# Two stages of a fused two-layer kernel: half of GpSimd's sums moved to VectorE, and column sums made by TensorE

## Chip, cores and metric

One core of one Trainium2 chip runs the whole program in one launch. The metric is the device time in microseconds of that core, from the start of the program to its end. All data is float32 except where said.

## The reference, cut to what matters

Two "metaformer" layers work on an image `x` of shape (4, 56, 56, 128): batch 4, 56 rows, 56 columns, 128 channels. Layer 0 is a 7x7 neighbourhood attention and a spectral filter of the token sequence (causal convolution with 16 filters for "plus" and "minus", then expert matrices). Layer 1 is a message layer and a recurrence over all 3136 tokens. The two stages that the change touches are the last step of the spectral filter (the inverse transform back to time) and the message layer:

```python
# layer 0, second half: the kernel does this convolution by transforms of its own
U_plus = jnp.fft.irfft(Vf[None, :, :, None] * Uf_p[:, :, None, :], n=n, axis=1)[:, :sl]
...
# layer 1, first half: inputs is the layer norm of x over the channels
message_m = jnp.sum(inputs, axis=2)            # sum over the columns of each image row
message_k = jnp.sum(inputs, axis=1)            # sum over the rows of each image column
z_self = jnp.einsum('bmkd,hd->bmkh', inputs, Wself)
z_m = jnp.einsum('bmd,hd->bmh', message_m, Wm)[:, :, None, :]
z_k = jnp.einsum('bkd,hd->bkh', message_k, Wk)[:, None, :, :]
return z_self + z_m + z_k
...
# layer 1, second half
Wx = batch_norm(x_norm @ W.T); yt = sigmoid(wx_t + yt @ V.T)   # 3136 steps, one after the other
```

## The kernel before, in words

The image stands in SBUF as `X`, 128 channels on the partitions and 4 x 3136 tokens on the free axis; `N` is a second buffer of this shape for its norm. The kernel is written by hand with one instruction stream for each engine and semaphores between them; each engine works in program order, so an instruction that waits holds up everything behind it on its engine. `B` is 4 (images), `T` is 3136 (tokens of an image), `CH` is 448 (a chunk of tokens, 8 image rows), `CPI` is 7 (chunks of an image). There are 8 PSUM banks of 512 float32 columns.

The program goes through stages in this order: attention, forward transform, filter loop over chunks of frequencies, **inverse**, a layer norm (`norm(2)`), **messages**, a second layer norm (`norm(3)`), a product with statistics, and the recurrence (3136 steps in which TensorE and ScalarE take turns, with filler products on TensorE in between).

**Inverse.** Sixteen parts `n` (4 images by 4 phases). For each, SyncE loads `y_in[n % 2]` (L392) from DRAM; it may load part `n` when both sums of part `n - 2` are done (semaphores `y_gapped` and `y_summed`). VectorE adds the two halves of `y_in` into one half of `y_half` (`sums_of`, L1366), and GpSimd subtracts them into the other (L522, `y_gapped`). `fold` then makes `y_w` with four VectorE instructions (L1380 to L1383), TensorE multiplies it with `untable` into two banks (L822), ScalarE scales each bank into `back` (L1057), and VectorE adds it to `X` (L1397). VectorE's order in each turn of the loop is: `sums_of(n + 1)`, `fold(n + 1)`, the two additions of part `n`. `X` itself comes back from DRAM by four loads put in after parts 1, 2, 5 and 9 (`x_again`, L382).

**Messages.** For each image `b`, VectorE takes the row sums (L1405) and the column sums (L1406) of `N`; TensorE multiplies them with `Wm` and `Wk` into bank 7 (L835, L836), ScalarE copies the result into `lines` (L1064, `lines_kept`), TensorE multiplies the 7 chunks of `N` with `Wself` into banks 0 to 6 (L841), and VectorE adds each bank to `X` (L1422). GpSimd spreads `lines` over the image, into `N` (L528), once all 7 chunks of the image are multiplied; VectorE adds that to `X` in one instruction (`add_lines`, L1413), one image later than the banks.

Of the kernel before, what the change touches and what calls it, by code (L numbers as in the profile page):

```python
# [104 lines left out]
def build(nc, x, qkv_w, qkv_b, rpb, proj_w, proj_b, sigma, phi, M_u, M_plus, M_minus, log_w, gumbel,  # L105
          Wself, Wm, Wk, Wr, Vr, gamma, beta, out):
    with ExitStack() as ctx:
# [3 lines left out]
        def sem(name):  # L111
            return ctx.enter_context(nc.semaphore(name))
# [31 lines left out]
        ar16 = sb("ar16", [C, 2], F16)  # L144
        sums = sb("sums", [C, 2, B, H])
        stats = sb("stats", [C, NCH, 6])
# [109 lines left out]
        untable_loaded = sem("untable_loaded"); x_back = [sem(f"x_back{b}") for b in range(B)]  # L256
        y_loaded = [sem("y_loaded0"), sem("y_loaded1")]; y_gapped = sem("y_gapped"); y_summed = sem("y_summed"); inv_scaled = sem("inv_scaled"); w_made = sem("w_made"); inv_mm = sem("inv_mm"); inv_added = sem("inv_added")
        sums_done = sem("sums_done"); msg_mm = sem("msg_mm"); msg_added = sem("msg_added")
        lines_mm = sem("lines_mm"); lines_kept = sem("lines_kept"); lines_spread = sem("lines_spread")
        lines_added = sem("lines_added")  # L260
# [13 lines left out]
        def _(sp):  # L274
# [111 lines left out]
            for n in range(LPH * B):  # L386
                if n >= 2:
                    sp.wait_ge(y_gapped, n - 1)
                    sp.wait_ge(y_summed, n - 1)
                b, t = n // LPH, n % LPH  # L390
                row = (t * B + b) * 2
                sp.dma_start(y_in[:, n % 2].rearrange("i r k c e -> i r (k c) e"),  # L392
                             y_d.ap()[row:row + 2].rearrange("r (n i) e -> i r n e", i=FR)).then_inc(y_loaded[n % 2], 16)
                if n in (1, 2, 5, 9):
                    x_again((1, 2, 5, 9).index(n))
# [11 lines left out]
        def _(pool):  # L407
# [108 lines left out]

            for n in range(LPH * B):
                pool.wait_ge(y_loaded[n % 2], 16 * (n // 2 + 1))
                if n >= 2:
                    pool.wait_ge(w_made, n - 1)  # L520
                y = y_in[:, n % 2].rearrange("i r (h k) c e -> i r h (k c e)", h=2)
                pool.tensor_tensor(y_half[:, n % 2, 1].rearrange("i r k n -> i r (k n)"), y[:, :, 0], y[:, :, 1], ALU.subtract  # L522
                                   ).then_inc(y_gapped, 1)

            for b in range(B):
                pool.wait_ge(msg_mm, CPI * b + CPI)
                pool.wait_ge(lines_kept, b + 1)
                pool.tensor_tensor(N[:, b * T:(b + 1) * T].rearrange("p (h w) -> p h w", h=H),  # L528
                                   lines[:, b, 0:H].unsqueeze(2).broadcast_to([C, H, W]),
                                   lines[:, b, H:H + W].unsqueeze(1).broadcast_to([C, H, W]),  # L530
                                   ALU.add).then_inc(lines_spread, 1)
# [12 lines left out]
        def _(pe):  # L544
# [286 lines left out]
            for b in range(B):  # L831
                pe.wait_ge(sums_done, 2 * b + 2)
                if b:
                    pe.wait_ge(lines_kept, b)
                pe.matmul(bank[7][:, 0:H], WT[:, WM, :], sums[:, 0, b, :], start=True, stop=True)  # L835
                pe.matmul(bank[7][:, H:H + W], WT[:, WK_, :], sums[:, 1, b, :], start=True, stop=True  # L836
                          ).then_inc(lines_mm, 1)
                if b:
                    pe.wait_ge(msg_added, CPI * b)
                for r in range(CPI):  # L840
                    pe.matmul(bank[r][:, 0:CH], WT[:, WSELF, :], N[:, b * T + r * CH:b * T + (r + 1) * CH],  # L841
                              start=True, stop=True).then_inc(msg_mm, 1)
# [57 lines left out]
        def _(act):  # L900
# [160 lines left out]

            for b in range(B):
                act.wait_ge(lines_mm, b + 1)
                act.copy(lines[:, b, :], bank[7][:, 0:H + W]).then_inc(lines_kept, 1)  # L1064
            norm(3, 1)
# [26 lines left out]
        def _(dve):  # L1092
# [269 lines left out]
            def sums_of(n):  # L1362

                dve.wait_ge(y_loaded[n % 2], 16 * (n // 2 + 1))
                y = y_in[:, n % 2].rearrange("i r (h k) c e -> i r h (k c e)", h=2)
                dve.tensor_tensor(y_half[:, n % 2, 0].rearrange("i r k n -> i r (k n)"), y[:, :, 0], y[:, :, 1], ALU.add  # L1366
                                  ).then_inc(y_summed, 1)

            def fold(n):

                dve.wait_ge(y_gapped, n + 1)
                dve.wait_ge(y_summed, n + 1)
# [30 lines left out]

            def line_sums(b):
                dve.tensor_reduce(sums[:, 0, b, :], grid[:, b], AX.X, ALU.add).then_inc(sums_done, 1)  # L1405
                dve.tensor_reduce(sums[:, 1, b, :], grid[:, b].rearrange("p h w -> p w h"), AX.X,  # L1406
                                  ALU.add).then_inc(sums_done, 1)

# [5 lines left out]

            line_sums(0)
            for b in range(B):
                if b + 1 < B:
                    line_sums(b + 1)
                for r in range(CPI):
# [71 lines left out]
```

## Time and profile before

| what | value |
|---|---|
| median of 3 runs | 3717.17 us |
| lowest and highest run | 3715.25 and 3722.0 us |
| profiled execution, own time | 3718.61 us |
| its span on the trace | 3716.7 us |
| inverse, first sum to start of `norm(2)` | 1642.75 to 1770.26 us |
| messages, end of `norm(2)` to start of `norm(3)` | 1835.6 to 1907.4 us |
| recurrence | 2013 us to the end |

Times in the rows are microseconds from the start of the span, unless marked ns. PE is TensorE's matmuls, PEld its weight loads, DVE is VectorE, ACT is ScalarE, POOL is GpSimd and SP is SyncE. L822 is line 822 of the kernel. A float32 product shows as two records. A row of the timeline may hold several instructions that follow one another (x64).

### The profile page before, as it was taken

Reading aid. Unit: us, or ns where it says so; the run is one execution under the profiler, and the core shown is the slowest. Engines: PE = TensorE matmul, PEld = TensorE weight load, DVE = VectorE, ACT = ScalarE, POOL = GpSimd, SP = SyncE. Lnnn points to the kernel's source line nnn. Section 1 sums busy time; section 2 is a strip of 40 time slices with the busy share of each in tenths; the row PEclk is TensorE's granted clock in tenths of the full one; section 3 lists DMA queues with packets and bytes.
Section 4 is the critical chain, followed back from the end, with each engine's and each line's share of the span. In section 5 each row is a group of like instructions: output and inputs, shape, how many; then the busy total and the mean of one; then the engine's idle time right before and its main releaser. Section 6 shows DMA issues by size and latency. Waiting matters only on the chain.

```text
span 3716.7 us, 165832 instructions
## 1 busy us (share of the span) xinstructions
PE 3284.6 (88%) x68813; PEld 1797.1 (48%) x68813; DVE 1516.6 (41%) x3464; ACT 1568.5 (42%) x5664; POOL 622.7 (17%) x754
## 2 busy tenths in 40 slices
PE   5999999987799999978777888888888888888888
PEld 3455555534588888868323333333333333333333
DVE  4766676685677777759884000000000000000000
ACT  3566575632466666632214333333333333333333
POOL 1011010125644444433010000000000000000000
PEclk8999999998799999989888999999999999999999
DMA  5000000035222222244000000000000000000000
GB/s 98 6 9 13 20 2 19 8 117 164 75 41 41 41 41 41 41 112 130 0 0 2 4 4 4 4 4 4 4 4 4 4 4 4 4 4 4 4 4 5
DMA packets 191635, 101.59 MB, mean 27 GB/s; under 512 B 127793, under 2 KB 179445, under 8 KB 189119
## 3 DMA queue, kind: packets, MB, share of 16 engines
q1 hardware_dynamic: 188584, 85.96, 9.8%
q0 software_dynamic: 2896, 13.64, 1.0%
q8 instruction: 89, 1.46, 0.2%
q14 instruction: 66, 0.53, 0.0%
HBM read 56.67 MB, written 42.14 MB: 27 GB/s over the span
## 4 chain that ended last, share of the span: by engine, by line
PE 29%; ACT 15%; issue 6%; DVE 3%; DVEq 0%; ACTq 0%; POOL 0%; POOLq 0%
PE bank L875 24%; ACT WORK L1081 14%; PE bank L580 1%; PE bank L859 1%; PE bank L867 1%; PE bank L595 1%; DVE N L1148 1%; PE bank L852 0%; DVE sums L1406 0%; PE bank L586 0%; DVE sums L1405 0%; DVE X L1422 0%; PE bank L822 0%; ACT A L1070 0%; DVE N L1159 0%
## 5 line engine op out<-in xcount | busy, mean ns | idle before, releaser
L884 PE MATMUL bank<-spread_w 128*32 128x512 f16 x11656 | 1157.4, 377 | 0.0
L875 PEld LDWEIGHTS bank<-WORK,WT 128*32 128x32 f32 x25088 | 494.7, 108 | 1120.7 <-ACT WORK L1081 1117.7
L1081 ACT ACTIVATE WORK<-bank 128x4 f32<-128x4 f32 x3136 | 542.9, 173 | 1156.3 <-PE bank L875 1156.3
L875 PE MATMUL bank<-WORK,WT 128*32 128x4 f32 x25088 | 770.0, 183 | 184.7 <-ACT WORK L1081 9.4
L1452 DVE COPY WORK<-bank 112x128 f32<-112x128 f32 x112 | 32.7, 292 | 1622.6 <-PE bank L867 1622.6
L1352 DVE COPY G<-bank 128x512 f32<-128x512 f32 x784 | 496.0, 685 | 162.5 <-PE bank L767 98.5
L1029 ACT COPY G<-bank 128x512 f32<-128x512 f32 x784 | 418.8, 594 | 229.6 <-PE bank L767 148.4
L789 PE MATMUL bank<-G,E 128*32 128x128 f32 x12544 | 406.7, 276 | 3.2 <-issue 3.2
L538 POOL TENSOR_TENSOR WORK<-X,WORK 128x112 f32<-128x112 f32 x112 | 53.3, 476 | 1758.5 <-ACT WORK L1081 1758.5
L884 PEld LDWEIGHTS bank<-spread_w 128*32 128x32 f16 x11656 | 347.6, 99 | 0.0
L789 PEld LDWEIGHTS bank<-G,E 128*32 128x32 f32 x12544 | 327.9, 110 | 24.3 <-issue 4.4
L767 PE MATMUL bank<-V_c,M_st 54*128 54x64 f16 x9408 | 183.2, 192 | 15.4 <-POOL V_c L481 14.4
L767 PEld LDWEIGHTS bank<-V_c,M_st 54*128 54x128 f16 x9408 | 159.7, 95 | 55.7 <-issue 54.8
L450 POOL TENSOR_TENSOR WORK<-A,unit 128x280 f32<-128x280 f32 x112 | 73.0, 653 | 589.2 <-PE bank L645 377.4
L636 PE MATMUL bank<-A 32*112 32x280 f32 x896 | 164.4, 445 | 6.8
L1227 DVE COPY WORK<-bank 120x448 f32<-120x448 f32 x224 | 129.7, 619 | 65.2 <-PE bank L658 64.3
L595 PE MATMUL bank<-SIDE,spread_w 128*128 128x448 f32 x224 | 108.1, 613 | 30.2 <-DVE SIDE L1153 28.4
L954 ACT ACTIVATE A<-A,WORK 112x280 f32<-112x280 f32 x224 | 116.4, 521 | 39.0 <-DVE WORK L1199 39.0
L954 ACT ACTIVATE WORK<-WORK 112x280 f32<-112x280 f32 x224 | 116.4, 521 | 38.9 <-DVE WORK L1199 38.9
L822 PE MATMUL bank<-untable,y_w 98*128 98x196 f32 x512 | 99.6, 359 | 35.1 <-DVE y_w L1383 34.8
L745 PE MATMUL bank<-table,xt 98*128 98x392 f32 x256 | 98.3, 538 | 32.1 <-DVE halves L1254 32.1
L923 ACT ACTIVATE SIDE<-N 128x448 f32 (+1 forms) x112 | 61.2, 577 | 146.0 <-DVE N L1148 145.8
(209 smaller groups left out, 3533.1 us busy)
## 6 DMA issues: line engine op xcount, KB each, us to landing
u_freq_d<-u_f POOLq DMA_DIRECT2D x16, 784.0 KB, 4.6
u_in<-u_freq_d SPq DMA_DIRECT2D x49, 256.0 KB, 2.9
y_freq_d<-y_out SPq DMA_DIRECT2D x196, 64.0 KB, 1.6
y_in<-y_freq_d SPq DMA_DIRECT2D x16, 784.0 KB
out_dram<-WORK SPq DMA_DIRECT2D x448, 14.0 KB
A<-in_x_dram SPq DMA_DIRECT2D x4, 1568.0 KB, 21.4
x_parked_d<-X SPq DMA_DIRECT2D x4, 1568.0 KB, 5.9
X<-x_parked_d SPq DMA_DIRECT2D x4, 1568.0 KB, 10.3
```

The costliest lines, as they stand in the source:

```text
L595: pe.matmul(bank[5 + u % 3][:, 0:CH], spread_w[:, u, :], S2[:, 1, :], start=True, stop=True).then_inc(ln_spread, 1)
L636: pe.matmul(bank[i % 3][0:TP, 0:NK], qT[p, t, :], kpad[p, r0:r0 + KR, c0:c0 + KC], start=True, stop=True).then_inc(qk_mm, 1)
L767: mm = pe.matmul(bank[3 * par + LANE[k]][:, 2 * PART * x:2 * PART * (x + 1)], M_st[rows, E_BLOCK * k + x, :], V_c[s][rows, par].rearrange( ...
L789: mm = pe.matmul(bank[6 + s][32 * j:32 * j + 32, g * C:(g + 1) * C], left.rearrange("p m b n -> p (m b n)"), G[s][:, l % 2 * 2 + l // 2, 4 ...
L822: mm = pe.matmul(bank[2 * (n % 2) + h][:, (p % 2) * QUART:(p % 2 + 1) * QUART], y_w[:, n % 2, p, r, c * C:(c + 1) * C], untable[:, c, p, r ...
L875: mm = pe.matmul(bank[s][o:o + C // 4, B * t:B * t + B], WT[:, WV_R, o:o + C // 4], prev, start=False, stop=True, skip_group_check=True)
L884: pe.matmul(bank[6][o:o + C // 4, :], filler[:, o:o + C // 4], filler[:, 0:512], start=True, stop=True, skip_group_check=True)
L954: last = act.activation(logits[s][:, h, :], logits[s][:, h, :], ACT.Exp, bias=aneg[:, 4 * s + h:4 * s + h + 1], accum_out=aden[:, q % 2, t ...
L1029: act.copy(o[:, :, E_BLOCK * k:E_BLOCK * k + n], bank[LANE[k]][:, :].rearrange("p (e n) -> p n e", e=n)).then_inc(g_kept_a, 1)
L1081: act.activation(ys[:, s, B * t:B * t + B], bank[s][:, B * t:B * t + B], ACT.Sigmoid).then_inc(y_ready, 1)
L1227: dve.tensor_copy(probsT[0:120, s, c, :], bank[3 + c][0:120, 0:CH]).then_inc(p_kept_v, 1)
L1352: dve.tensor_copy(o[:, :, E_BLOCK * k + at:E_BLOCK * k + at + n], bank[3 + LANE[k]][:, :].rearrange("p (e n) -> p n e", e=n)).then_inc(g_k ...
```

## The change

In the inverse, VectorE now does both halves: `sums_of` issues the addition and, right behind it, the subtraction; GpSimd's loop and the semaphore `y_gapped` are gone, so `fold` and the load of `y_in` wait for VectorE alone.

In the messages, the order of sum and product is turned round for the columns. TensorE multiplies all 7 chunks of `N` with `Wk`, accumulating them in the first 448 columns of bank 7. A chunk is 8 image rows, so what stands there afterwards is 8 partial rows by 56 columns, and VectorE sums the 8 with one reduction that reads the bank with a stride (`column_lines`). The row sums stay on VectorE (`row_sums`) and their product with `Wm` goes into columns 448 to 503 of the same bank. ScalarE's copy of bank 7 is gone: VectorE copies the 56 row values as well, and signals `cols_kept` in place of `lines_kept`. VectorE's order is now `row_sums(0)`, and then for each image: `column_lines(b)`, `row_sums(b + 1)`, the seven additions of the banks, `add_lines(b - 1)`.

```diff
--- before.py
+++ after.py
@@ -142,7 +142,7 @@
         nrm = sb("nrm", [C, 24])
         parity = sb("parity", [C, 2])
         ar16 = sb("ar16", [C, 2], F16)
-        sums = sb("sums", [C, 2, B, H])
+        sums = sb("sums", [C, B, H])
         stats = sb("stats", [C, NCH, 6])
         bn = sb("bn", [C, 8])
         unit = sb("unit", [C, 1])
@@ -254,9 +254,9 @@
         formed_a = sem("formed_a"); formed_v = sem("formed_v"); g_kept_a = sem("g_kept_a"); g_kept_v = sem("g_kept_v")
         applied = sem("applied"); y_kept = sem("y_kept"); y_stored = [sem("y_stored0"), sem("y_stored1")]
         untable_loaded = sem("untable_loaded"); x_back = [sem(f"x_back{b}") for b in range(B)]
-        y_loaded = [sem("y_loaded0"), sem("y_loaded1")]; y_gapped = sem("y_gapped"); y_summed = sem("y_summed"); inv_scaled = sem("inv_scaled"); w_made = sem("w_made"); inv_mm = sem("inv_mm"); inv_added = sem("inv_added")
-        sums_done = sem("sums_done"); msg_mm = sem("msg_mm"); msg_added = sem("msg_added")
-        lines_mm = sem("lines_mm"); lines_kept = sem("lines_kept"); lines_spread = sem("lines_spread")
+        y_loaded = [sem("y_loaded0"), sem("y_loaded1")]; y_summed = sem("y_summed"); inv_scaled = sem("inv_scaled"); w_made = sem("w_made"); inv_mm = sem("inv_mm"); inv_added = sem("inv_added")
+        sums_done = sem("sums_done"); cols_kept = sem("cols_kept"); msg_mm = sem("msg_mm"); msg_added = sem("msg_added")
+        lines_mm = sem("lines_mm"); lines_spread = sem("lines_spread")
         lines_added = sem("lines_added")
         wx_mm = sem("wx_mm"); wx_stats = sem("wx_stats"); wx_kept = sem("wx_kept"); bn_step = sem("bn_step")
         wx_normed = sem("wx_normed"); wx_placed = sem("wx_placed")
@@ -385,7 +385,6 @@
             sp.wait_ge(y_stored[1], 64 * (CHUNKS // 2))
             for n in range(LPH * B):
                 if n >= 2:
-                    sp.wait_ge(y_gapped, n - 1)
                     sp.wait_ge(y_summed, n - 1)
                 b, t = n // LPH, n % LPH
                 row = (t * B + b) * 2
@@ -514,17 +513,9 @@
             cut_filters(CHUNKS - 1, 0)
             windows(CHUNKS - 1, 0)
 
-            for n in range(LPH * B):
-                pool.wait_ge(y_loaded[n % 2], 16 * (n // 2 + 1))
-                if n >= 2:
-                    pool.wait_ge(w_made, n - 1)
-                y = y_in[:, n % 2].rearrange("i r (h k) c e -> i r h (k c e)", h=2)
-                pool.tensor_tensor(y_half[:, n % 2, 1].rearrange("i r k n -> i r (k n)"), y[:, :, 0], y[:, :, 1], ALU.subtract
-                                   ).then_inc(y_gapped, 1)
-
             for b in range(B):
                 pool.wait_ge(msg_mm, CPI * b + CPI)
-                pool.wait_ge(lines_kept, b + 1)
+                pool.wait_ge(cols_kept, b + 1)
                 pool.tensor_tensor(N[:, b * T:(b + 1) * T].rearrange("p (h w) -> p h w", h=H),
                                    lines[:, b, 0:H].unsqueeze(2).broadcast_to([C, H, W]),
                                    lines[:, b, H:H + W].unsqueeze(1).broadcast_to([C, H, W]),
@@ -829,11 +820,13 @@
             norm(2)
             pe.wait_ge(ln_out, ONE + 3 * NCH)
             for b in range(B):
-                pe.wait_ge(sums_done, 2 * b + 2)
                 if b:
-                    pe.wait_ge(lines_kept, b)
-                pe.matmul(bank[7][:, 0:H], WT[:, WM, :], sums[:, 0, b, :], start=True, stop=True)
-                pe.matmul(bank[7][:, H:H + W], WT[:, WK_, :], sums[:, 1, b, :], start=True, stop=True
+                    pe.wait_ge(cols_kept, b)
+                for r in range(CPI):
+                    pe.matmul(bank[7][:, 0:CH], WT[:, WK_, :], N[:, b * T + r * CH:b * T + (r + 1) * CH],
+                              start=(r == 0), stop=(r == CPI - 1), skip_group_check=True)
+                pe.wait_ge(sums_done, b + 1)
+                pe.matmul(bank[7][:, CH:CH + H], WT[:, WM, :], sums[:, b, :], start=True, stop=True, skip_group_check=True
                           ).then_inc(lines_mm, 1)
                 if b:
                     pe.wait_ge(msg_added, CPI * b)
@@ -1059,9 +1052,6 @@
 
             norm(2, 0)
 
-            for b in range(B):
-                act.wait_ge(lines_mm, b + 1)
-                act.copy(lines[:, b, :], bank[7][:, 0:H + W]).then_inc(lines_kept, 1)
             norm(3, 1)
 
             with act.Fori(0, B) as b:
@@ -1363,12 +1353,12 @@
 
                 dve.wait_ge(y_loaded[n % 2], 16 * (n // 2 + 1))
                 y = y_in[:, n % 2].rearrange("i r (h k) c e -> i r h (k c e)", h=2)
-                dve.tensor_tensor(y_half[:, n % 2, 0].rearrange("i r k n -> i r (k n)"), y[:, :, 0], y[:, :, 1], ALU.add
+                dve.tensor_tensor(y_half[:, n % 2, 0].rearrange("i r k n -> i r (k n)"), y[:, :, 0], y[:, :, 1], ALU.add)
+                dve.tensor_tensor(y_half[:, n % 2, 1].rearrange("i r k n -> i r (k n)"), y[:, :, 0], y[:, :, 1], ALU.subtract
                                   ).then_inc(y_summed, 1)
 
             def fold(n):
 
-                dve.wait_ge(y_gapped, n + 1)
                 dve.wait_ge(y_summed, n + 1)
                 if n >= 2:
                     dve.wait_ge(inv_mm, 2 * n - 2)
@@ -1401,10 +1391,14 @@
             dve.wait_ge(ln_out, ONE + 3 * NCH)
             grid = N[:, :].rearrange("p (b h w) -> p b h w", b=B, h=H)
 
-            def line_sums(b):
-                dve.tensor_reduce(sums[:, 0, b, :], grid[:, b], AX.X, ALU.add).then_inc(sums_done, 1)
-                dve.tensor_reduce(sums[:, 1, b, :], grid[:, b].rearrange("p h w -> p w h"), AX.X,
-                                  ALU.add).then_inc(sums_done, 1)
+            def row_sums(b):
+                dve.tensor_reduce(sums[:, b, :], grid[:, b], AX.X, ALU.add).then_inc(sums_done, 1)
+
+            def column_lines(b):
+                dve.wait_ge(lines_mm, b + 1)
+                dve.tensor_copy(lines[:, b, 0:H], bank[7][:, CH:CH + H])
+                dve.tensor_reduce(lines[:, b, H:H + W], bank[7][:, 0:CH].rearrange("p (h w) -> p w h", w=W), AX.X,
+                                  ALU.add).then_inc(cols_kept, 1)
 
             def add_lines(b):
                 dve.wait_ge(lines_spread, b + 1)
@@ -1412,10 +1406,11 @@
                 xs = X[:, b * T:(b + 1) * T]
                 dve.tensor_tensor(xs, xs, N[:, b * T:(b + 1) * T], ALU.add).then_inc(lines_added, 1)
 
-            line_sums(0)
+            row_sums(0)
             for b in range(B):
+                column_lines(b)
                 if b + 1 < B:
-                    line_sums(b + 1)
+                    row_sums(b + 1)
                 for r in range(CPI):
                     dve.wait_ge(msg_mm, CPI * b + r + 1)
                     xs = X[:, b * T + r * CH:b * T + (r + 1) * CH]
```

## Rows read from the trace of the kernel before

**Rows 1.** Page, part 1: busy time, share of the span and instructions
```profile
PE 3284.6 (88%) x68813; PEld 1797.1 (48%) x68813; DVE 1516.6 (41%) x3464; ACT 1568.5 (42%) x5664; POOL 622.7 (17%) x754
```

**Rows 2.** Windows: us, busy and (instructions) per engine, TensorE clock, DMA share, GB/s
```profile
1642.00:1770.26 128.26, 99.58 (x512) 95.72 (x513) 111.44 (x112) 33.28 (x128) 43.78 (x16) 0.88 0.49 144
1835.60:1907.40 71.80, 34.71 (x73) 17.09 (x73) 70.32 (x40) 1.01 (x4) 21.79 (x4) 0.71 0.00 0
1835.00:1845.80 10.80, 0.80 (x4) 0.83 (x5) 10.77 (x4) 0.00 (x0) 0.00 (x0) 0.63 0.00 0
2100.00:2500.00 400.00, 357.09 (x8914) 135.47 (x8910) 15.16 (x52) 128.26 (x741) 12.36 (x26) 1.00 0.02 4
```

**Rows 3.** Groups by form, 1642 to 1771 us, the inverse (mean in ns)
```profile
L822 PE MATMUL bank<-untable,y_w 98*128 98x196 f32 x512 | 99.6, 359 | 35.1 <-DVE y_w L1383 34.8
...
L522 POOL TENSOR_TENSOR y_half<-y_in 98x1024 f32<-98x1024 f32 x16 | 43.8, 2736 | 97.6 <-DMA y_in<-y_freq_d 97.4
L1397 DVE TENSOR_TENSOR X<-X,back 128x392 f32<-128x392 f32 x32 | 31.7, 1018 | 12.4 <-ACT back L1057 12.4
L1366 DVE TENSOR_TENSOR y_half<-y_in 98x1024 f32<-98x1024 f32 x16 | 25.9, 1621 | 21.5 <-DMA y_in<-y_freq_d 21.5
L1381 DVE TENSOR_TENSOR y_w<-y_half 98x512 f32<-98x512 f32 x16 | 19.6, 1222 | 0.0
L1380 DVE TENSOR_TENSOR y_w<-y_half 98x512 f32<-98x512 f32 x16 | 19.2, 1198 | 3.6 <-POOL y_half L522 2.2
...
L1382 DVE TENSOR_TENSOR y_w<-y_half 98x512 f32<-98x512 f32 x16 | 10.9, 682 | 0.0
```

**Rows 4.** Timeline of the inverse, first part: start, duration, idle before
```profile
1642.75 1.23 DVE L1366 TENSOR_TENSOR y_half<-y_in 98x1024 f32<-98x1024 f32 x1 [21.48 <-DMA y_in<-y_freq_d]
1642.80 6.30 POOL L522 TENSOR_TENSOR y_half<-y_in 98x1024 f32<-98x1024 f32 x2 [30.51 <-DMA y_in<-y_freq_d]
...
1651.00 13.74 PE L822 MATMUL bank<-untable,y_w 98*128 98x196 f32 x64 [17.40 <-DVE y_w L1383]
...
1660.54 0.87 DVE L1397 TENSOR_TENSOR X<-X,back 128x392 f32<-128x392 f32 x1 [1.95 <-ACT back L1057]
```

**Rows 5.** Timeline of the inverse, later parts and its end
```profile
1724.06 1.20 DVE L1366 TENSOR_TENSOR y_half<-y_in 98x1024 f32<-98x1024 f32 x1
...
1729.26 1.22 DVE L1366 TENSOR_TENSOR y_half<-y_in 98x1024 f32<-98x1024 f32 x1
...
1738.82 1.21 DVE L1366 TENSOR_TENSOR y_half<-y_in 98x1024 f32<-98x1024 f32 x1
...
1745.26 2.36 POOL L522 TENSOR_TENSOR y_half<-y_in 98x1024 f32<-98x1024 f32 x1 [7.01 <-DMA y_in<-y_freq_d]
...
1762.47 0.85 DVE L1397 TENSOR_TENSOR X<-X,back 128x392 f32<-128x392 f32 x1
...
1770.26 3.27 PE L580 MATMUL bank<-X,mean_w 128*128 128x448 f32 x8 [2.01 <-DVE X L1397]
```

**Rows 6.** Groups by form, 1835 to 1907.4 us, the messages
```profile
L841 PE MATMUL bank<-N,WT 128*128 128x448 f32 x56 | 31.4, 731 | 8.7 <-DVE X L1422 8.7
L1406 DVE TENSOR_REDUCE sums<-N 128x56 f32<-128x3136 f32 x4 | 23.8, 5950 | 0.0
L528 POOL TENSOR_TENSOR N<-SIDE 128x3136 f32<-128x3136 f32 x4 | 21.8, 5448 | 125.3 <-PE bank L841 125.3
L1413 DVE TENSOR_TENSOR X<-X,N 128x3136 f32<-128x3136 f32 x4 | 18.4, 4630 | 0.0
L1422 DVE TENSOR_TENSOR X<-X,bank 128x448 f32<-128x448 f32 x28 | 15.7, 631 | 1.4 <-PE bank L841 1.0
...
L1405 DVE TENSOR_REDUCE sums<-N 128x56 f32<-128x3136 f32 x4 | 13.7, 3419 | 0.0
```

**Rows 7.** Timeline of the messages, their end
```profile
1895.28 5.44 POOL L528 TENSOR_TENSOR N<-SIDE 128x3136 f32<-128x3136 f32 x1 [11.21 <-PE bank L841]
1895.77 11.57 DVE L1413 TENSOR_TENSOR X<-X,N 128x3136 f32<-128x3136 f32 x2
```

## The prediction, made before the changed kernel ran

> **What bounds the kernel now.** I read the page first, then windows by stage, then the groups and the timeline of the two stages that the change touches. Over the whole span TensorE is busy 88% and VectorE 41% [rows 1], but that is an average over stages, and most of it is the recurrence: from 2013 us on TensorE and ScalarE take turns at 741 steps in 400 us, 0.54 us a step, with VectorE busy 15 us of the 400 [rows 2]. No edit touches that loop. So the change can only act between 1642.75 and 1907.4 us, in two stages, and what they give is a constant taken off ahead of the recurrence.
>
> In the inverse (127.5 us from its first sum to the start of the norm) VectorE is busy 111 us, TensorE 100 and GpSimd 44 [rows 2]. VectorE is the bound, and the groups show that much of its busy time is no work: L1380 and L1381 do what L1382 does (512 columns), yet take 1198 and 1222 ns in the mean against its 682 [rows 3]. L1366 takes 1.20 us alone [rows 5] and 1.62 in the mean, L1397 0.85 and 1.02 [rows 3, 5]. Sum of the excess: L1366 25.9 - 16 x 1.21 = 6.5; L1380 19.2 - 10.9 = 8.3; L1381 8.7; L1397 31.7 - 32 x 0.85 = 4.5; 28 us in all. The place where it is plainest is the end of the messages: GpSimd's spread starts at 1895.28 and holds until 1900.72, and two additions of VectorE that start at 1895.77 take 11.57 us together, where the group's usual one takes about 3.4 [rows 6, 7] (that number is (18.4 - 11.57) / 2). 11.57 - 2 x 3.42 = 4.7, nearly the 4.95 us that GpSimd had left. VectorE stands still while GpSimd runs, if both of its operands are in SBUF. L1422, with one operand in a bank, has a mean of 631 ns over 28, with no such tail.
>
> In the messages (71.8 us) VectorE is busy 70.3 of 71.8 and TensorE 34.7, at a mean granted clock of 0.71 [rows 2]. The largest term is the column sums, 23.8 us, 5.95 us each against 3.42 for the row sums of as many elements [rows 6]: the stride makes them dear.
>
> **The change, part 1: inverse.** Removed: 16 subtractions of GpSimd, 43.8 us on its own queue, and with them VectorE's 28 us of standing still. Nothing was queued behind them there that is due before the messages. Added on VectorE: 16 subtractions of 98x1024, at the price of the addition on the same operands, 1.20 us: 19.2 us. Net 28 - 19 = 9 us less on the engine that bounds; waits change too, so I rebuild the timeline.
>
> - A turn without GpSimd in it takes 1729.26 - 1724.06 = 5.20 us [rows 5]. With the subtraction it is 6.4 us. TensorE needs 99.6 / 16 = 6.2 us a part in the mean as its clock is now [rows 3], and less at full clock: it stays just under VectorE.
> - Start: VectorE's first sum is at 1642.75 as before; sum, subtraction and four folds (1.2 + 1.2 + 2.5 + 0.1) end at about 1647.8, and TensorE starts at 1647.9 in place of 1651.0 [rows 4]: GpSimd's two first subtractions (6.30 us) stood in that path. Part 0 comes out of TensorE and ScalarE 10.4 us after TensorE's start (1651.0 to the end of L1397 at 1661.4), so now at 1658.3; VectorE has nothing more to do until then, because part 2's sums are behind those additions on its queue. Then sums and folds of part 2 end at 1663.2.
> - 13 more turns of 6.4 us: `fold(15)` ends at 1746.4; it ended at 1762.47 before [rows 5].
> - Tail: before, 1770.26 - 1762.47 = 7.8 us, of which TensorE still worked off its lag. Product, scaling and addition of the last part, 5.5 + 1.0 + 0.9 us, leave it at 7.5. `norm(2)` starts at 1753.9, 16.4 us earlier.
> - Loads: a load is issued when both sums of the part are done. After L1366 ended at 1740.03, GpSimd took the new data at 1745.26, 5.2 us later, having waited for the DMA [rows 5]. In the new order there are two turns less the sums, 2 x 6.4 - 2.4 = 10.4 us, for it: hidden. If the reloads of `X` double its time, it is just late.
> - TensorE's clock is 0.88 in this stage [rows 2]. A stretch at half clock makes a part dearer than 6.4 us, which then does cost. I take 1.5 us off for this: **15 us** gained. Bounds: 9 (only the net on VectorE) to 18.
>
> **Part 2: messages.** Removed: four column sums, 23.8 us of VectorE, and ScalarE's four small copies, which lay beside other work. Added on TensorE: 4 x 7 chunks with `Wk`, 14 records each. 8 records of this form take 3.27 us at full clock [rows 5], so 14 take 5.5 us; at the mean of this stage before, 31.4 / 56 x 14 = 7.9 us [rows 6]. Added on VectorE: four copies of 56 columns and four reductions of 448. No row shows a strided reduction out of a bank. Low bound: the row sums' 3.42 / 3136 per element gives 0.49 us; high bound: the column sums' 5.95 / 3136 gives 0.85; with start and copy 0.2 to 0.4 us more (L1422, 448 columns with a bank, takes 0.63 in all). I take the strided price, since this read is strided too: 1.0 us for both, bounds 0.7 to 1.3, so 4 us in all and not more than 1.2 off.
>
> The Trainium skill (VectorE: DVE Perf Modes, the section on the TRN2 errata) prices a read from PSUM at 120 cycles and one for each element, with no word on stride. By it the two instructions would take 0.59 and 0.18 us, 0.77 us an image, and the sum would come out 0.9 us lower. No row before shows the pair, so this case's trace doesn't decide it.
>
> The schedule, in us after the norm's last output (1835.6): TensorE's `Wk` product of image 0 starts at once and ends at 5.6. The clock there: from 1835.0 to 1845.8 it was 0.63 in the mean with TensorE nearly idle [rows 2], above the lower level of 1.2 GHz (0.50), so part of that stretch had been granted at 2.4; I take it that the products meet the upper level and then keep it, since TensorE is busy almost without a gap. The `Wm` product ends at 6.0, after the row sums (3.4). `column_lines(0)` 6.0 to 7.0; row sums of image 1 to 10.4; `Wself` products of image 0 to 11.5; the seven additions end at 14.2. TensorE: `Wk` of image 1 to 17.0, lines at 17.4. VectorE waits 3.2 us for that: this is the new wait, in the place of the sums. Image by image it goes on so:
>
> - TensorE's lines ready at 6.0, 17.4, 28.8, 40.2; its `Wself` products end at 11.5, 22.9, 34.3, 45.7.
> - VectorE: `column_lines` done at 7.0, 18.4, 32.8, 44.4; bank additions end at 14.2, 25.6, 40.0, 48.2; `add_lines` at 31.8 (held until 28.4 by GpSimd's spread of image 1, 22.9 to 28.4), 43.4, 54.6 (held until 51.2 by the last spread, 45.7 to 51.2) and 58.0.
>
> `norm(3)` starts at 58.1 and not at 71.8: 13.7 us. What lies beside what: TensorE's added 22 us are hidden but for the first 6 and the 3.2 us wait; GpSimd's spreads (5.45 us each) are on the path twice. If TensorE ran at the mean clock of before, it would be the bound (16.1 us an image) and its last product would end at 64.5, the last spread at 70 and `add_lines` at 76.8: 5 us slower than before. Taken: **13.5 us**, bounds -5 and 18 (no hold-ups by GpSimd).
>
> **Sum.** 15 + 13.5 = 28.5 us. The profiled execution took 3718.6 (span 3716.7 and 1.9 around it), so 3690.1; it lies 1.4 us over the median of the runs, so the forecast for the median is **3688.7 us**. The three runs before lie within 6.8 us, so 0.2% (7.4 us) is about what can be told from no change.
>
> **Rivals.**
> - *Low clock*, 12%. TensorE, now needed by VectorE in both stages, drops to half clock in pauses and becomes the bound. For it: 0.88 and 0.71 before [rows 2]. Against: its pauses shrink. Messages lose 5, inverse gains 13: 3709 us; half of it, 3699. The Trainium skill (TensorE: Matmul & The Clock Gate, HAM oscillation) says that short waits in a loop can keep the clock switching; the 0.88 agrees that it does.
> - *Loads late*, 7%. `y_in` with `X` beside it takes 10 us or more and each turn waits; the inverse gains only the 9 us of the low bound: 3695 us.
> - *The change doesn't do what it says*, 3%. The long VectorE instructions have another cause than GpSimd and stay; then 19.2 us are added in the inverse and 13.5 taken off in the messages: 3723 us, no change that can be told. Against it: the overlap in [rows 7], whose length fits.
> - *Slower*, 4%. TensorE's and ScalarE's programs change in length ahead of the recurrence, and its steps come out otherwise. At 3136 steps, 9 ns each cancel the whole gain, 11.5 ns each make it slower by 0.2%: 12 ns give 3727 us. For it: the loop is 1700 us of hand-over between engines. Against: no instruction of it changes.
> - *Forecast*, 74%: 3680 to 3697.
>
> **Range.** 3679 (both high bounds less one or two us: 3718.6 - 36 - 1.4 = 3681, and two for the runs' spread) to 3702 (halfway into low clock, and late loads). Outside lie the worst of the clock rival, slower and no change: about 15%. Chances: faster 0.90 (the forecast, late loads, most of low clock), same 0.05, slower 0.05.
>
> **What would show it.** Right: no L1380 or L1381 over 0.75 us, turns of about 6.4 us, `norm(2)` 15 to 16 us earlier; a reduction of 448 from bank 7 under 1.1 us; VectorE waiting for TensorE some 3 us once or twice in the messages; TensorE's clock near 1.0 there; two of four `add_lines` long; the step of the recurrence at 0.54 us. Wrong: a granted clock at 0.7 in the messages, SyncE's loads as the releaser of VectorE's sums, VectorE waiting on `Wk` in every image, or a recurrence whose steps differ.

## The result, and the profile after

| | before | changed |
|---|---|---|
| median, us | 3716.28 (4 runs, 3715.25 to 3722.0) | 3676.1 (4 runs, 3672.05 to 3680.45) |
| ratio | | 0.9889, 95% interval 0.9872 to 0.9906 |
| profiled execution, own time | 3718.61 | 3680.45 |

The kernel became 40.2 us faster where 28.5 us were forecast; 3676.1 lies below the range, which ended at 3679. The two profiled executions, 38.3 us of span apart, split like this (starts and ends read from the timelines, to about 0.1 us):

| stretch, us | before | changed | difference | forecast |
|---|---|---|---|---|
| start of the program to the inverse | 1642.8 | 1638.2 | -4.6 | 0 |
| inverse, to the start of `norm(2)` | 127.5 | 114.3 | -13.2 | -15 |
| `norm(2)` | 65.3 | 65.4 | 0 | 0 |
| messages, to the start of `norm(3)` | 71.8 | 56.0 | -15.8 | -13.5 |
| `norm(3)` | 68.5 | 67.0 | -1.5 | 0 |
| product, statistics | 37.6 | 37.5 | 0 | 0 |
| recurrence, first to last sigmoid | 1698.1 | 1694.9 | -3.2 | 0 |

Page of the changed kernel, part 1, the answer to [rows 1]:

```profile
PE 3282.8 (89%) x68861; PEld 1792.4 (49%) x68861; DVE 1485.9 (40%) x3484; ACT 1570.1 (43%) x5660; POOL 579.8 (16%) x738
```

Windows of the changed kernel: the inverse, its first and its second part, the messages, the first 5 us of `norm(3)`, and 400 us of the recurrence. The number ahead of the DMA share is TensorE's granted clock.

```profile
1638.20:1752.46 114.26, 96.15 (x512) 92.56 (x513) 101.00 (x128) 33.38 (x128) 0.00 (x0) 0.91 0.55 160
1638.20:1700.00 61.80, 51.56 (x256) 50.38 (x256) 53.21 (x67) 16.31 (x64) 0.00 (x0) 0.83 0.73 219
1700.00:1752.46 52.46, 44.59 (x256) 42.18 (x257) 47.79 (x62) 17.07 (x66) 0.00 (x0) 1.00 0.33 91
1817.88:1873.95 56.07, 43.46 (x121) 22.17 (x121) 50.73 (x44) 0.00 (x0) 21.80 (x4) 0.92 0.00 0
1873.95:1878.95 5.00, 5.00 (x8) 2.33 (x8) 1.65 (x3) 1.15 (x2) 0.00 (x0) 0.59 0.00 0
2078.00:2478.00 400.00, 356.94 (x8918) 135.57 (x8922) 15.18 (x52) 128.61 (x740) 12.43 (x27) 1.00 0.02 4
```

Against [rows 2]: the messages' clock went from 0.71 to 0.92, the inverse's only from 0.88 to 0.91, and half of the inverse still runs at 0.83. The recurrence's pace is the same, 740 steps where it was 741.

Groups by form of the changed kernel in the inverse (lines have moved: L813 was L822, L1387 was L1397, L1356 was L1366, L1370 and L1371 were L1380 and L1381; L1357 is the new subtraction):

```profile
L813 PE MATMUL bank<-untable,y_w 98*128 98x196 f32 x512 | 96.2, 351 | 25.3 <-DVE y_w L1373 25.3
L1387 DVE TENSOR_TENSOR X<-X,back 128x392 f32<-128x392 f32 x32 | 25.9, 843 | 12.7 <-ACT back L1050 12.7
L1357 DVE TENSOR_TENSOR y_half<-y_in 98x1024 f32<-98x1024 f32 x16 | 19.6, 1225 | 0.0
L1356 DVE TENSOR_TENSOR y_half<-y_in 98x1024 f32<-98x1024 f32 x16 | 19.6, 1223 | 23.0 <-DMA y_in<-y_freq_d 23.0
...
L1370 DVE TENSOR_TENSOR y_w<-y_half 98x512 f32<-98x512 f32 x16 | 11.1, 692 | 0.6
...
L1371 DVE TENSOR_TENSOR y_w<-y_half 98x512 f32<-98x512 f32 x16 | 10.9, 684 | 0.0
```

VectorE's instructions are down to their own length: 692 and 684 ns where [rows 3] had 1198 and 1222, 843 for 1018, 1223 for 1621. The added subtraction costs 19.6 us.

Timeline of the changed inverse:

```profile
1638.20 1.23 DVE L1356 TENSOR_TENSOR y_half<-y_in 98x1024 f32<-98x1024 f32 x1 [22.98 <-DMA y_in<-y_freq_d]
...
1643.23 13.88 PE L813 MATMUL bank<-untable,y_w 98*128 98x196 f32 x64 [14.24 <-DVE y_w L1373]
...
1652.92 0.85 DVE L1387 TENSOR_TENSOR X<-X,back 128x392 f32<-128x392 f32 x1 [2.10 <-ACT back L1050]
...
1667.73 1.22 DVE L1356 TENSOR_TENSOR y_half<-y_in 98x1024 f32<-98x1024 f32 x1
...
1672.68 12.56 PE L813 MATMUL bank<-untable,y_w 98*128 98x196 f32 x64 [1.50 <-DVE y_w L1373]
...
1681.80 1.21 DVE L1356 TENSOR_TENSOR y_half<-y_in 98x1024 f32<-98x1024 f32 x1
```

The later turns of the changed inverse:

```profile
1727.34 1.24 DVE L1356 TENSOR_TENSOR y_half<-y_in 98x1024 f32<-98x1024 f32 x1
...
1733.67 1.20 DVE L1356 TENSOR_TENSOR y_half<-y_in 98x1024 f32<-98x1024 f32 x1
...
1739.94 1.23 DVE L1356 TENSOR_TENSOR y_half<-y_in 98x1024 f32<-98x1024 f32 x1
```

TensorE's last two parts in the kernel before, where the granted clock is 1.00:

```profile
1757.37 10.88 PE L822 MATMUL bank<-untable,y_w 98*128 98x196 f32 x64 [1.77 <-DVE y_w L1383]
```

Two turns of the first half take 1681.80 - 1667.73 = 14.07 us, 7.03 each; two of the second half 12.60, 6.30 each (6.4 was forecast). In the first half TensorE needs 12.56 us for 64 records, where 64 at full clock take 10.88 (the line of before), and it has paused 1.50 us ahead of each such pair. Three pairs, six turns, are slow like this.

Groups of the changed kernel in the messages (L826 is the new product with `Wk`, L834 the one with `Wself`, L1399 and L1400 the new reads of bank 7, whose output `lines` lies in the buffer `SIDE`):

```profile
L834 PE MATMUL bank<-N,WT 128*128 128x448 f32 x56 | 22.0, 544 | 0.4 <-DVE X L1417 0.4
L519 POOL TENSOR_TENSOR N<-SIDE 128x3136 f32<-128x3136 f32 x4 | 21.8, 5451 | 239.3 <-PE bank L834 239.3
L826 PE MATMUL bank<-N,WT 128*128 128x448 f32 x56 | 21.8, 541 | 0.7 <-DVE N L1149 0.7
...
L1407 DVE TENSOR_TENSOR X<-X,N 128x3136 f32<-128x3136 f32 x4 | 19.9, 4996 | 0.0
...
L1417 DVE TENSOR_TENSOR X<-X,bank 128x448 f32<-128x448 f32 x28 | 15.2, 613 | 0.0
...
L1395 DVE TENSOR_REDUCE sums<-N 128x56 f32<-128x3136 f32 x4 | 13.6, 3410 | 0.0
...
L1400 DVE TENSOR_REDUCE SIDE<-bank 128x56 f32<-128x448 f32 x4 | 2.5, 612 | 0.0
...
L1399 DVE COPY SIDE<-bank 128x56 f32<-128x56 f32 x4 | 0.8, 210 | 5.3 <-PE bank L829 5.3
```

The column sums' 23.8 us of [rows 6] have become 3.3 us on VectorE and 21.8 on TensorE. The strided reduction of 448 out of a bank takes 612 ns, no more than the addition of 448 beside it (613): here the stride costs nothing. TensorE's old product is cheaper too, 22.0 us for 31.4, because its clock stays up.

From the timeline of the same stage, the new wait of VectorE for TensorE and the long additions of the spread (L1407):

```profile
1834.37 0.22 DVE L1399 COPY SIDE<-bank 128x56 f32<-128x56 f32 x1 [2.96 <-PE bank L829]
...
1842.08 6.40 DVE L1407 TENSOR_TENSOR X<-X,N 128x3136 f32<-128x3136 f32 x1
...
1863.80 10.10 DVE L1407 TENSOR_TENSOR X<-X,N 128x3136 f32<-128x3136 f32 x2
```

### The profile page after: what moved, and what is told of

It is laid out like the page before. It is cut to its first block, busy times and chain, and to the rows that moved or that the text cites. A ratio compares the mean times of both kernels' runs of the same rounds, so it can differ in the third digit from the quotient of the medians.

```text
span 3678.4 us, 165894 instructions
## 1 busy us (share of the span) xinstructions
PE 3282.8 (89%) x68861; PEld 1792.4 (49%) x68861; DVE 1485.9 (40%) x3484; ACT 1570.1 (43%) x5660; POOL 579.8 (16%) x738
## 4 chain that ended last, share of the span: by engine, by line
PE 48%; ACT 15%; issue 7%; DVE 4%; POOL 1%; DMA 0%; DVEq 0%; SPq 0%; ACTq 0%; POOLq 0%
PE bank L868 24%; ACT WORK L1071 14%; PE bank L780 11%; PE bank L758 4%; PE bank L763 3%; PE bank L571 1%; PE bank L813 1%; PE bank L852 1%; PE bank L860 1%; PE bank L586 1%; DVE N L1138 1%; PE bank L845 0%; PE bank L577 0%; DVE y_half L1356 0%; DVE y_half L1357 0%
## 5 line engine op out<-in xcount | busy, mean ns | idle before, releaser
L571 PE MATMUL bank<-X,mean_w 128*128 (+1 forms) x224 | 95.3, 570 | 26.9 <-issue 12.2
```

What stands on the lines that cost most here:

```text
L571: pe.matmul(bank[u][:, 0:CH], mean_w[:, :], X[:, ds((4 * i + u) * CH, CH)], start=True, stop=True).then_inc(ln_mean, 1)
```

## Experiments

Ten further kernels ran. The stages of each profile, by the same marks as above ("stand" is explained with the fifth). `norm(2)` is left out; no edit touches its instructions, and it takes 64.4 to 66.9 us over the twelve profiles.

| kernel | inverse begins | inverse | messages | `norm(3)` | stand | recurrence | ratio to before (95%) |
|---|---|---|---|---|---|---|---|
| before | 1642.8 | 127.5 | 71.8 | 68.5 | 2.3 | 1698.1 | |
| changed | 1638.2 | 114.3 | 56.0 | 67.0 | 0.3 | 1694.9 | 0.9889 (0.9872 to 0.9906) |
| copy of before | 1639.6 | 126.9 | 72.1 | 68.6 | 2.4 | 1698.2 | 0.9996 (0.9987 to 1.0005) |
| inverse alone | 1637.2 | 121.0 | 71.8 | 68.6 | 2.3 | 1697.2 | 0.9961 (0.9947 to 0.9974) |
| messages alone | 1641.6 | 129.7 | 56.1 | 66.2 | 0.3 | 1694.5 | 0.9943 (0.9929 to 0.9956) |
| GpSimd too | 1638.8 | 140.6 | 56.1 | 67.0 | 0.3 | 1695.1 | 0.9981 (0.9971 to 0.9991) |
| TensorE longer, at the start | 1638.7 | 129.0 | 71.7 | 68.5 | 2.3 | 1698.3 | 1.0003 (0.9994 to 1.0012) |
| filled inverse | 1643.4 | 108.4 | 56.0 | 66.8 | 2.8 | 1697.6 | 0.9901 (0.9887 to 0.9916) |
| spread apart | 1638.7 | 114.5 | 51.5 | 68.5 | 0.3 | 1695.2 | 0.9893 (0.9879 to 0.9908) |
| all three | 1644.0 | 107.9 | 51.5 | 64.9 | 2.1 | 1696.6 | 0.9879 (0.9865 to 0.9893) |
| TensorE longer, late | 1637.7 | 127.6 | 72.1 | 68.6 | 0.3 | 1694.8 | 0.9993 (0.9983 to 1.0003) |
| all three, longer | 1641.0 | 108.7 | 51.5 | 64.9 | 0.3 | 1694.4 | 0.9878 (0.9864 to 0.9893) |

**1. A copy of the kernel before.** No edit.

> The kernel before, unchanged, as a kernel of its own: it shows what the stages that no edit touches do from one execution to the next. In the two profiles at hand the changed kernel was 4.6 us ahead before the inverse began, and another 4.9 us were won behind the messages (norm(3), the product with statistics, the first steps of the recurrence). Theory A (those 9.5 us are chance: arrival of the first loads, and where TensorE's clock rises): ratio 1.000 within 0.2%, and in its profile at least one of the two stretches off by 2 us or more from the profile of before. Theory B (they are an effect of the change): the copy's stretches agree with before within 1 us, inverse starting at 1642 to 1643.5 us, recurrence entered 106 us after the messages end.

Ratio 0.9996. The copy begins the inverse at 1639.6 us, 3.2 before the first profile, so theory A holds there: over all twelve profiles that mark lies between 1637.2 and 1644.0, with old and new kernels mixed. The 4.6 us at the start are chance. But `norm(3)` (68.6) and the recurrence (1698.2) agree with before to 0.1 us. So theory A fails on those 4.7 us as far as one copy can tell (experiment 5 comes back to 0.9 of them).

**2. The inverse alone.** GpSimd's loop and `y_gapped` go as in the change (not shown here), the messages stay as before.

```diff
-                dve.tensor_tensor(y_half[:, n % 2, 0]..., ALU.add).then_inc(y_summed, 1)
+                dve.tensor_tensor(y_half[:, n % 2, 0]..., ALU.add)
+                dve.tensor_tensor(y_half[:, n % 2, 1]..., ALU.subtract).then_inc(y_summed, 1)
```

> Only the inverse changed: VectorE takes sum and difference. By the profile of the changed kernel the inverse took 114.3 us in place of 127.5, so both theories expect 13 us there (the prediction said 16.4, less 1.5 for the clock; at full clock throughout it would be 17 to 18). Total by A: 13 to 18 us faster, ratio 0.995 to 0.9965. By B (program shape helps elsewhere too): 18 us or more, ratio under 0.995, if this half is the one that carries it.

Medians 3718.18 before and 3702.07: 16.1 us, as by A. Yet the profile has only 6.5 us of it in the inverse: 121.0 us at this clock:

```profile
1637.20:1758.20 121.00, 103.41 (x513) 101.02 (x513) 101.55 (x128) 33.37 (x128) 0.00 (x0) 0.84 0.52 151
```

VectorE's 101.6 us are those of the changed kernel (101.0), but TensorE's clock is 0.84, and slow turns go on to the end of the stage, where they stopped halfway in the changed kernel. The code of the inverse is the same in both, so how many turns are slow isn't fixed by it. The five runs point the same way: the fastest, 3696.9 us, has a mean granted clock of 0.973, the slowest, 3708.6, one of 0.968; the profiled one (3705.9, 0.968) is among the slow.

**3. The messages alone.** The diff of the messages, without that of the inverse.

> Only the messages changed: TensorE makes the column sums in bank 7. By the profile of the changed kernel the stage took 56.1 us in place of 71.8. A: 15 to 18 us faster, ratio 0.995 to 0.996, and the two halves add up to the whole change within 3 us. B: this half gives 20 us or more, the surplus outside the stage. The prediction's term was 13.5.

Medians 23.1 us apart, more than A's 15 to 18: B's result. The stage gave 15.7, and outside of it `norm(3)` took 66.2 and the recurrence 1694.5, 5.9 us less than before. The halves, 16.1 and 23.1, add up to 39.2 against 40.2 for the whole.

**4. GpSimd works as well.** Not shown here: the load of `y_in` waits for `y_gapped` again, and VectorE waits for the last one ahead of `norm(2)`.

```diff
+            for n in range(LPH * B):
+                pool.wait_ge(y_loaded[n % 2], 16 * (n // 2 + 1))
+                if n >= 2:
+                    pool.wait_ge(y_gapped, n - 1)
+                ...
+                pool.tensor_tensor(y_spare[:, n % 2], y[:, :, 0], y[:, :, 1], ALU.subtract).then_inc(y_gapped, 1)
```

> The changed kernel, but GpSimd makes the 16 differences as well, into a buffer that nobody reads; VectorE's folds don't wait for it, only the next load of y_in does. It takes away the share of the work but keeps the company. If GpSimd's reads hold VectorE's two-input instructions (the prediction's reason): VectorE's stage grows by about 28 us, no less than 20, the inverse takes 135 to 145 us in place of 114, with some instructions of the folds at 2.7 us and more; the kernel is 20 to 28 us slower than the changed one, ratio to before about 0.995. Rival (the long instructions had another cause, and the gain is the wait for GpSimd that went away): the inverse stays within 3 us of 114 and the ratio at 0.989.

140.6 us, 26.3 more than the changed kernel, in the hold-up theory's span (the spans of the two profiles differ by 27.3 us, the medians, from different rounds, by 34). Groups of this kernel in the inverse:

```profile
L523 POOL TENSOR_TENSOR y_spare<-y_in 98x1024 f32<-98x1024 f32 x16 | 49.5, 3094 | 105.9 <-DMA y_in<-y_freq_d 105.8
L1366 DVE TENSOR_TENSOR y_half<-y_in 98x1024 f32<-98x1024 f32 x16 | 30.2, 1888 | 22.1 <-DMA y_in<-y_freq_d 22.1
L1380 DVE TENSOR_TENSOR y_w<-y_half 98x512 f32<-98x512 f32 x16 | 29.4, 1835 | 0.6
...
L1367 DVE TENSOR_TENSOR y_half<-y_in 98x1024 f32<-98x1024 f32 x16 | 23.9, 1492 | 0.0
```

VectorE's folds wait for nothing that GpSimd makes here, and still L1380 has a mean of 1835 ns for 692. The two waits that are left cost nothing: the 22.1 us ahead of L1366 are those before the very first sum (23.0 in the changed kernel), and GpSimd's last difference ends at 1763.1 us, 16 us before `norm(2)` starts. The excess of the three groups over the changed kernel is 10.6 + 18.3 + 4.3 = 33 us. It is the company that costs, not the hand-over. That is the prediction's cause of VectorE's standing still; its 28 us are worked out from the groups of before.

**5. TensorE's program longer, at its start.** Of the recurrence's 3.2 us, 2.3 have one place. The first 100 steps take 56.86 us before and 54.58 in the changed kernel, and the stand lies in them. The other 3035 take 1641.3 and 1640.3 us; over the twelve profiles they take 1639.8 to 1641.3, with long and short stands mixed, so the last 0.9 us are within that scatter. TensorE's steps around its first entry into the loop, kernel before:

```profile
2028.09 0.24 PE L875 MATMUL bank<-WORK,WT 128*32 128x4 f32 x8
...
2030.91 0.25 PE L875 MATMUL bank<-WORK,WT 128*32 128x4 f32 x8 [2.34 <-issue]
```

and of the changed kernel:

```profile
1993.03 0.24 PE L868 MATMUL bank<-WORK,WT 128*32 128x4 f32 x8
...
1993.86 0.24 PE L868 MATMUL bank<-WORK,WT 128*32 128x4 f32 x8 [0.35 <-ACT WORK L1071]
```

Steps come every 0.54 us. Here TensorE stands 2.34 us before, with "issue" as the releaser (it waited for nothing that the profile shows), and 0.3 in the changed kernel; that is the stand in the table. After the long one the clock dips too: 0.76 from 2033.3 to 2038.3 us of before, against 1.00 in the changed kernel at the same steps.

```diff
             pe.wait_ge(consts, 1)
+            for _ in range(24):
+                pe.matmul(bank[7][0:4, 0:2], mean_w[:, 0:4], mean_w[:, 0:2], start=True, stop=True, ...)
```

> The kernel before, with 24 tiny products (4x2 outputs, 96 records of weights and products, as many as the message edit adds) put into TensorE's program at the very start, while it waits for the weights. In all three profiles with the old messages TensorE stands for 2.3 to 2.4 us, waiting for nothing that the profile shows, at its first entry into the recurrence's loop, and the recurrence takes 1697.2 to 1698.2 us; in all three with the new messages it stands 0.33 us and the recurrence takes 1694.5 to 1695.1. Theory B (the length of TensorE's program ahead of the loop, that is where the loop's code lies, decides it): the stand falls to about 0.3 us and the recurrence to about 1695, 3 us faster in all, ratio 0.999. Theory C (it comes from what the messages leave behind in time, clock or traffic): the stand stays at 2.3 us, recurrence 1698, ratio 1.000.

Theory B's first form fails: stand 2.3, recurrence 1698.3, ratio 1.0003.

**6. Filled inverse.**

```diff
+            pe.wait_ge(y_kept, TWO + CHUNKS)
             for n in range(LPH * B):
+                if n == 0:
+                    pe.wait_ge(y_loaded[0], 16)
+                idle_work(10 if n == 0 else 4)
                 pe.wait_ge(w_made, n + 1)
```

> The changed kernel, with filler products on TensorE in the inverse: ten while it waits for the first part, four (0.9 us at full clock) before each later part, into bank 7. In the changed kernel's profile turns 2 to 6 took 7.03 us each at a granted clock of 0.83 and turns 7 to 15 took 6.30 at 1.00; with the inverse alone changed the stage took 121.0 us. If pauses of 1.5 us are what lowers the clock and the low clock is what the prediction's 6.4 us turns lacked: clock 0.95 or more in the stage, all turns at 6.3 us, the stage 107 to 110 us, 4 to 7 us faster than the changed kernel, ratio 0.987 to 0.988. Rival (the slow turns come from the reloads of X beside the loads of y_in, which fall into the same stretch): turns 2 to 6 stay at 7 us with the clock at 1.00, stage 113 to 115 us.

```profile
1643.40:1751.80 108.40, 104.20 (x582) 91.18 (x582) 100.95 (x128) 33.30 (x128) 0.00 (x0) 0.99 0.59 168
```

The clock is 0.99, turns 3 to 14 (counted from 0) take 6.28 to 6.35 us, and the stage 108.4: the clock theory holds, the reloads of `X` are not to blame for the 7 us turns. Turns 1 and 2 (7.85 and 7.61) now wait 0.16 and 1.22 us for the loads of `y_in`. The whole kernel is no faster than the changed one (0.9901), against the expected 4 to 7 us: this profile began the inverse 5.2 us later, `norm(2)` took 1.5 us more, and the long stand is back, 2.8 us, recurrence 1697.6. New messages and a long stand in one kernel: theory C of experiment 5, that the messages leave something behind, doesn't explain this.

**7. Spread apart.**

```diff
-                pool.wait_ge(msg_mm, CPI * b + CPI)
                 pool.wait_ge(cols_kept, b + 1)
-                pool.tensor_tensor(N[:, b * T:(b + 1) * T]...
+                pool.tensor_tensor(spread_out[:, b]...
...
-                dve.tensor_tensor(xs, xs, N[:, b * T:(b + 1) * T], ALU.add)...
+                dve.tensor_tensor(xs, xs, spread_out[:, b], ALU.add)...
```

> The changed kernel, with GpSimd's spread written into a free buffer and not over N, so that it need not wait for the Wself products and runs beside VectorE's reductions and bank additions. In the changed kernel two of the four additions of the spread are long (6.40 us, and 10.10 for two where 6.84 would do): 6.2 us of standing still. Hold-up theory: the first goes away, the last is cut to 1 or 2 us, the stage goes from 56.0 to 52 us, 4 us faster, ratio 0.988. Rival (TensorE's 10.74 us an image bounds the stage, and VectorE's hold-ups lie in its shadow): 56 us, no gain.

51.5 us, and the additions' group is down from 19.9 us to this:

```profile
L1407 DVE TENSOR_TENSOR X<-X,A 128x3136 f32<-128x3136 f32 x4 | 14.4, 3629 | 0.0
```

The stage gained 4.5 us as by the hold-up theory. The median (3676.33) shows nothing of it, where 4 us were expected: `norm(3)` took 68.5 in this profile and gave 1.5 back, the other 3 us can't be told from the runs' scatter.

**8. All three**, with fillers ahead of `norm(3)` as well:

```diff
+            pe.wait_ge(cols_kept, B)
+            idle_work(8)
+            pe.wait_ge(lines_added, B - 1)
+            idle_work(14)
             pe.wait_ge(lines_added, B)
```

> The changed kernel with both of these, and 22 filler products on TensorE while it waits for the last additions of the messages, so that the norm behind them starts at full clock (its first eight products took 5.31 us in the changed kernel, 3.27 where the clock is full). If the three add up: inverse 108 us, messages 52, norm(3) 65 to 66 in place of 67, together 11 to 12 us faster than the changed kernel, ratio 0.986. Rival: fillers make TensorE late in its own stage and give back what they win, ratio 0.989 or above.

The stages add up (107.9, 51.5, 64.9), 13.0 us under the changed kernel's. The median is 3671.6 us, 43.4 under before, so only 3.2 us of the 13.0 show next to the changed kernel's 40.2; the ratio, 0.9879, lies between the 0.986 expected and the rival's 0.989. The two profiles' spans differ by 6.4 us: this one began the inverse 5.8 us later, which experiment 1 puts down to chance, and its stand is long again (2.1 us, recurrence 1.7 us longer).

**9. TensorE's program longer, late.** The 24 tiny products of experiment 5 in the kernel before, now behind the filter loop and `norm(2)`, where TensorE waits for the first sums.

> The kernel before, with the same 24 tiny products (96 records), now put between the filter loop and the recurrence's loop: at the start of the messages, where TensorE waits 9 us for the first sums. The stand at the first entry into the recurrence's loop has been long (2.1 to 2.8 us) in the kernel before, its copy, the inverse alone, the 96 records at the very start, and both kernels with fillers (280 and 368 records more than before, behind the filter loop); short (0.3 us) in the four kernels whose TensorE program is before's plus the 96 records of the new messages. Theory B2 (where the loop's code lies decides, counted from the last aligned loop): stand of 0.3 us, recurrence 1695 us, ratio 0.999. Theory C2 (96 records there aren't enough, the message stage itself matters): stand 2.3 us, recurrence 1698, ratio 1.000.

(The record counts given there for the kernels with fillers are wrong: 70 fillers are 140 records, so those kernels lie 236 and 280 behind before, and the next one 376.) The stand is gone and the recurrence takes 1694.8 us, with the old messages untouched (72.1) and `norm(3)` at 68.6. So 96 records more in TensorE's program, behind the filter loop, are enough to take the stand away, and nothing else of the change is needed for it. The ratio, 0.9993 with an interval that reaches 1.0003, is the size expected but doesn't clear noise; the profile does.

**10. All three, longer.** The same 24 products in experiment 8's kernel, ahead of the inverse.

> The kernel with the filled inverse, the spread apart and the fillers ahead of norm(3), with the 24 tiny products more in TensorE's wait ahead of the inverse. Theory B2, if the place counts modulo 256 records: it lies 464 behind before's place, that is 208, and nothing says short; if 64: 16 against 32, nothing either. The run tells only whether the stand moves with length at all in this kernel: from 2.1 us to another value, recurrence between 1694.5 and 1698 us. Theory C2: it stays within 0.1 us of 2.1. All other stages as in that kernel: inverse 108, messages 51.5, norm(3) 65 us; ratio 0.987 to 0.988.

Stand 0.3, recurrence 1694.4: it moves with length here too. This is the fastest kernel of all: 3669.6 us against 3715.2 for before in the same rounds (4 runs, 3668.7 to 3670.4), 45.6 us or 1.2%. Its interval overlaps that of the changed kernel, so that it beats it rests on the stages.

## Why the prediction was wrong

- **The step that failed** is its first conclusion: "the change can only act between 1642.75 and 1907.4 us", which put everything behind 1907.4 at 0. No instruction of the recurrence changed, but TensorE's program ahead of it grew by 96 records, and the stand at the entry of the loop fell from 2.3 us to 0.35. With the clock's dip behind it that is 2.3 us of the 3.2 that the recurrence gave; the other 0.9 lie within the scatter of the steps behind it. The "slower" rival had this mechanism, with its steps coming out otherwise by ns each and the sign against the change; it was one stand, once, and in favour. `norm(3)` gave 1.5 us more, 0 forecast.
- **What this step doesn't explain** is that the median lies outside the range. With 33.7 us, all that the profiles show behind the start of the inverse, the median would be 3682.6, inside 3679 to 3702. The other 6.5 us of the 40.2 put it outside, and they are chance or stay open, as said below.
- **Messages: 13.5 forecast, 15.8 measured.** The size was off in two terms. Reduction and copy out of bank 7 take 0.61 us and 0.21, about 0.75 together in sequence, and not 1.0: the strided price of the column sums didn't hold for this read of a bank. The estimate by what the Trainium skill (VectorE: DVE Perf Modes, the section on the TRN2 errata) states for reads from PSUM, 0.59 and 0.18 us, was the closer, within 0.03 us of both. And an image costs TensorE 10.74 us, where 11.4 was put in: 14 records take 5.26 to 5.33 us until the next product starts, not 5.5, and the `Wm` product 0.16, not 0.4. (The 5.5 doesn't follow from the row given for it either: 14 x 3.27 / 8 is 5.7.) The order of events was right: one new wait of 2.96 us of VectorE for TensorE, two long `add_lines`, and the clock at its upper level from the first product (1.00 from 1817 to 1850).
- **Inverse: 15 forecast, 13.2 measured.** The reason was right, and experiment 4 shows it: GpSimd's company costs VectorE more than the 19.6 us that the subtractions add (19.2 forecast). The turn was right at full clock, 6.30 for 6.4, and the start too (5.0 us from first sum to first product, 5.15 forecast). The allowance for the clock, 1.5 us, was too small in this profile: six slow turns cost 0.73 us each, 4.4 us. At 0.99 the stage takes 108.4. Over the runs it may have been nearer: the medians of the inverse alone are 16.1 us apart.
- **Ahead of the inverse: 0 forecast, 4.6 measured**, chance by experiment 1. Four runs of a kernel whose starts scatter over 7 us move a median by a few us; the range had 2 us for this. Without it the profiled difference is 33.7 us.
- **Sum.** 15.8 + 13.2 + 3.2 + 1.5 = 33.7 us where 28.5 was forecast; the medians say 40.2, their interval 35 to 48. I can't split the last 6.5 us between chance at the start and slow turns with four runs. The profiled execution was the slowest of the four (3680.45 us, mean granted clock 0.975); the two fastest, 3672.05 and 3672.98, have 0.978 and 0.979. So clock is in it, but no profile shows in which stage.
- **Rivals.** Low clock as a bound: in part, in the first half of the inverse; not in the messages. Loads late: not so. Another cause than GpSimd: refuted by experiment 4.

**What stays open.** By what rule the length of the program decides the stand: lengths behind the filter loop of before + 0 (long), + 96 (short), + 236 (long), + 280 (long), + 376 records (short) are known, counting each product and its weight load. Also why `norm(3)` is 1.5 to 2.3 us shorter in four kernels with the new messages and no fillers behind them and not in experiment 7: its first 5 us are granted 0.50 when it is 68.5 and 0.57 to 0.71 when it is shorter, and with fillers it is 1.00 and 64.9 us. So the clock goes with it throughout, but what raises it earlier wasn't tried apart.

## What to carry to other kernels

Before sharing work with GpSimd, add up how much longer VectorE's instructions with two SBUF operands are than their shortest; if this is more than the work itself (28 us against 19 here), take the work back. A reduction over chunks can be moved to TensorE by accumulating in a bank, if TensorE has slack and its products then keep its clock up (0.92 here, where it was 0.71). When a change touches an engine's program ahead of a loop, compare the first entry into the loop in both traces before giving the difference to the change.

## What the runs showed of the hardware that was not expected

- A stand of 2.1 to 2.8 us of TensorE with no releaser, at its first entry into a loop, that came and went with 96 records more or less between the filter loop and this one; 96 records at the start of the program changed nothing.
- TensorE at a mean granted clock of 0.83 in a stretch where it was busy 51.6 of 61.8 us, with one pause of 1.5 us every 14 us; fillers of 0.9 us between the parts brought it to 0.97 in the same stretch.
- A reduction of 128x448 over a stride of 56 takes 612 ns from a bank, 1.37 ns per element with its start in it; over the same stride in SBUF a reduction of 128x3136 took 1.90 ns per element.
